# Group-norm attention on one core: where v, the maxima and the output projection stand in a pair's sixteen steps

**Trace summary.** The page is one execution under the profiler, slowest core; times in us unless marked ns, Lnnn a source line. Parts: engine busy times, 40 slices in busy tenths (PEclk is TensorE's granted clock), DMA queues, the critical chain, the costliest instruction groups (busy, mean ns, idle before and its releaser), DMA issues.

```text
span 3614.7 us, 100951 instructions
## 1 busy us (share of the span) xinstructions
PE 3326.0 (92%) x40720; PEld 2036.3 (56%) x40720; DVE 2251.6 (62%) x3988; ACT 2782.6 (77%) x4101; POOL 2560.9 (71%) x2236
## 2 busy tenths in 40 slices
PE   3889999999999999999999999999999999999997
PEld 2555555555555555555555555555555555555554
DVE  7666665666666665665666666565665656655552
ACT  4677878878777777878778778777778778778775
POOL 4577777767767777777777777777777777777675
PEclk7999999999999999999999999999999999999999
DMA  3577778779777777777777777777777877777674
GB/s 108 98 138 136 150 138 151 150 133 164 138 143 153 141 147 147 151 137 155 150 137 156 141 147 150 139 152 139 154 142 144 154 143 148 142 137 140 135 140 109
DMA packets 1342929, 512.91 MB, mean 142 GB/s; under 512 B 1242368, under 2 KB 1291520, under 8 KB 1342464
## 3 DMA queue, kind: packets, MB, share of 16 engines
q1 hardware_dynamic: 1342464, 506.45, 73.0%
HBM read 69.74 MB, written 33.55 MB: 29 GB/s over the span
## 4 chain that ended last, share of the span: by engine, by line
PE 84%; DVE 11%; issue 2%; ACT 1%; POOL 1%; DMA 0%; SPq 0%; DVEq 0%; ACTq 0%; POOLq 0%
PE G L452 16%; PE F L531 12%; PE G L580 9%; PE G L482 8%; PE M L494 7%; PE O L537 7%; PE O L539 6%; PE O L538 6%; PE S L511 6%; PE S L512 6%; DVE mx L963 5%; DVE vb L947 1%; DVE yb L1008 1%; DVE fmx L953 1%; DVE bnst L866 1%
## 5 line engine op out<-in xcount | busy, mean ns | idle before, releaser
L1268 POOL TENSOR_TENSOR plo<-p,phi 128x512 f16<-128x512 f32 x1024 | 1217.1, 1189 | 508.3 <-ACT p L762 503.6
L1275 POOL TENSOR_TENSOR flo<-f,fhi 128x512 f16<-128x512 f32 x1024 | 1165.6, 1159 | 480.8 <-ACT f L773 480.7
L963 DVE TENSOR_REDUCE mx<-M 128x1 f32<-128x512 f32 x1016 | 699.4, 688 | 553.7 <-PE M L494 551.6
L953 DVE TENSOR_REDUCE fmx<-F 128x1 f32<-128x1024 f32 x512 | 626.3, 1223 | 623.0 <-PE F L531 620.5
L762 ACT ACTIVATE phi<-S 128x512 f16<-128x512 f32 x1024 | 620.8, 606 | 495.6 <-PE S L512 495.5
L452 PE MATMUL G<-xh,wT 128*128 128x512 f16 x3072 | 748.4, 380 | 5.4 <-DVE xh L927 5.4
L762 ACT ACTIVATE p<-S 128x512 f32<-128x512 f32 x1024 | 622.3, 608 | 0.0
L771 ACT ACTIVATE fhi<-F,fbias 128x1024 f16<-128x1024 f32 x512 | 572.7, 1119 | 21.1 <-DVE fbias L955 21.1
L773 ACT ACTIVATE f<-F,fbias 128x1024 f32<-128x1024 f32 x512 | 577.0, 1127 | 0.0
L531 PE MATMUL F<-qk 128*128 128x512 f16 x2048 | 527.0, 380 | 6.2 <-ACT f L773 6.1
L482 PE MATMUL G<-wT,xh 128*128 128x128 f16 x6144 | 416.2, 219 | 88.3 <-DVE vb L947 87.9
(11 more groups left out here) (113 smaller groups left out, 5382.8 us busy)
## 6 DMA issues: line engine op xcount, KB each, us to landing
xin<-in_x_dram SPq DMA_DIRECT2D x64, 512.0 KB, 4.0
qk<-qkhi SPq DMA_DIRECT2D x256, 128.0 KB, 3.0
qk<-qkhi SPq DMA_DIRECT2D x512, 64.0 KB, 2.1
yb<-in_x_dram SPq DMA_DIRECT2D x60, 512.0 KB, 3.8
out_dram<-yb SPq DMA_DIRECT2D x60, 512.0 KB, 2.9
qk<-qklo SPq DMA_DIRECT2D x128, 128.0 KB, 2.8
qk<-qklo SPq DMA_DIRECT2D x256, 64.0 KB, 2.2
fhiT<-fhi SPq DMA_TRANSPOSE x512, 3.1
```

Source lines behind the costliest of these rows:

```text
L953: nc.vector.tensor_reduce(fmx[:, n % 2:n % 2 + 1], F[:, :], AX.X, ALU.max, negate=True).then_inc(f_max, 1)
L963: nc.vector.reduce_max(mx2[:, t, half:half + 1], bank[:, :], AX.X).then_inc(reduced, 1)
L1268: nc.gpsimd.tensor_tensor(plo[:, s % 2, :], p32[:, s % 2, :], phi[:, s % 2, :], ALU.subtract).then_inc(plo_done, 1)
L1275: lo = nc.gpsimd.tensor_tensor(flo[:, n % 2, cols], f32[:, cols], fhi[:, n % 2, cols], ALU.subtract)
```

**Starting point.**

| | us |
|---|---|
| median of 3 runs | 3614.84 |
| lowest and highest of them | 3614.47, 3616.22 |
| the profiled execution | 3616.45 |
| its span, first to last instruction | 3614.7 |
| busy: PE, ACT, POOL, DVE | 3326.0, 2782.6, 2560.9, 2251.6 |

**Task.**

```python
x_norm = group_norm32(x, gamma, beta)
qkv = jnp.einsum('oc,bchw->bohw', w_qkv, x_norm) + b_qkv[None, :, None, None]
q, k, v = jnp.split(qkv, 3, axis=1)          # each (b, 8, 64, 1024)
attn = jnp.einsum('bhdn,bhdm->bhnm', q, k) * d ** (-0.5)
attn = jax.nn.softmax(attn, axis=-1)
out = jnp.einsum('bhnm,bhdm->bhdn', attn, v).reshape(b, c, h, w)
proj = jnp.einsum('oc,bchw->bohw', w_proj, out) + b_proj[None, :, None, None]
return x + proj
```

**Modification.** Three tables are set anew and the loops over the tiles follow. Every step from 7 to 14 has two tiles of maxima, one at the head of the filled-in work and one at its end; before, step 8 had one, step 13 three, the others two. The second half of v starts at step 9 in place of step 8 (two, three and three parts at steps 9, 10 and 11). The second half of the output projection starts at step 12 in place of 11, with its other two parts at 13; in the first pair of a batch all three of its parts stand at step 13.

```diff
-        V_PARTS = {5: range(0, 2), 6: range(2, 6), 7: range(6, 8), 8: range(8, 9), 9: range(9, 11), 10: range(11, 13),
-                   11: range(13, 16)}
+        V_PARTS = {5: range(0, 2), 6: range(2, 6), 7: range(6, 8), 9: range(8, 10), 10: range(10, 13), 11: range(13, 16)}
         V_EVAC = {8: 0, 12: 1}
 
-        MAX_TILES = {7: (0, 1), 8: (2,), 9: (3, 4), 10: (5, 6), 11: (7, 8), 12: (9, 10), 13: (11, 12, 13), 14: (14, 15)}
+        MAX_TILES = {t: (2 * (t - 7), 2 * (t - 7) + 1) for t in range(7, 15)}
...
-        Y_PARTS = {7: ((0, 0),), 8: ((0, 1),), 9: ((0, 2),), 11: ((1, 0),), 12: ((1, 1),), 13: ((1, 2),)}
+        Y_PARTS = {7: ((0, 0),), 8: ((0, 1),), 9: ((0, 2),), 12: ((1, 0),), 13: ((1, 1), (1, 2))}
         Y_END = {10: 0, 14: 1}
 
-        Y_PARTS_FIRST = {7: ((0, 0),), 8: ((0, 1),), 11: ((0, 2),), 12: ((1, 0),), 13: ((1, 1), (1, 2))}
+        Y_PARTS_FIRST = {7: ((0, 0),), 8: ((0, 1),), 11: ((0, 2),), 13: ((1, 0), (1, 1), (1, 2))}
...
                         project_v(g + 1, part, G[0])
-                for i in tiles[1:-1]:
-                    max_tile(g + 1, i, M)
                 if 0 < b < BATCH:
...
-                for i in tiles[-1:] if len(tiles) > 1 else ():
+                for i in tiles[1:]:
                     max_tile(g + 1, i, M)
```

More of the change, by code:

```diff
@@ L1146, in _ @@
                     outputs(g - (t < PREVIOUS), *OUTPUTS[t])
-                for i in tiles[1:-1]:
-                    reduce_tile(g + 1, i, M)
                 if has_next and t in QK_EVAC:
```

**After the run.** Change in run time: -4.1%.

| | before | after |
|---|---|---|
| median of 4 runs, us | 3614.82 | 3465.03 |
| the profiled execution, us | 3616.45 | 3464.76 |
| its span, us | 3614.7 | 3463.0 |

The ratio is 0.9585, with a 95% interval of 0.9568 to 0.9601: 150 us less, where 137 were forecast. The granted clock is 0.99 in the profiled execution.

The account below looks back on a forecast made before the run. TensorE, with 84% of the chain, was taken as the bound, standing still because of VectorE. Gains of 35.8 + 95.0 + 6.4 = 137 us gave 3479 for the profiled execution and 3478 for the median, range 3442 to 3515.

Parts of the forecast that it names:

- The split of v: Step 8: six matmuls of v wait for a bank DVE still reads; 1.57 us a pair goes to 0 in step 9.
- A usual pair: Fourth pair of a batch, 14 of them: waits fall from 3.30 to 0.74 us, gain 2.56.
- Second pairs: Second pair of a batch, 15 of them: waits fall from 3.94 to 1.76 us, gain 2.18.
- Third pairs: Third pair of a batch, 15 of them: gain 1.68 us, with step 12's second tile waiting 0.97.
- First pairs: 15 pairs: the finish wait goes, 0.95 at step 12 and 0.81 at step 13 remain; 4.96 to 2.49, gain 2.47.
- Batch 0: Four pairs without output projection: waits fall from 5.30 to 3.69 us, gain 1.61 a pair.
- The late transposes: Step 11's third output part comes some 1.4 us earlier and may wait for transposed outputs: put at 0, worst 21 us.
- Slower: Rival: DVE becomes the limit of steps 8, 10 and 12, costing 161 us, 3639; chance 0.02.
- v only moves: Rival: part 8 waits in step 9 as long as in step 8, 88 us back, 3566; chance 0.03.
- it does nothing: Rival: the stalls removed were not PE's limit, so the time stays at 3615; chance 0.02.
- A longer rest of x: Rival: second pairs' step 10 gets as slow as third pairs' step 11, 3490, or 3514 at three places; chance 0.08.
- More than forecast: Rival: the new waits at steps 8, 9, 12 and 13 do not come, 47 us better, 3431; chance 0.07.

Follow-up runs that it names:

- the experiment that moved PE one step closer: In first pairs, v's last three parts moved from step 11 to 12 and that half's split from 12 to 13, against the changed kernel: 3448.40 us.

**Why the prediction was right.**

The range held the time, and the sign and the mechanism were those forecast. Step by step:

- *The split of v* was the largest term. It went to 0 at its new place (0.01 a pair); moving v alone is worth 115 us of 150.
- *A usual pair.* Step 8's 0.09 and step 12's 0.09 came as forecast; the first tile of steps 9 and 13 waits 0.17 for a forecast 0.20. "First tile of step 11 again 0.16" missed: it is 0.24, since tile 8, now first in its step, carries the wait for the query's parts. Moving that wait brought it to 0.15. By the prediction's own test (no more than 0.2 there) this step is wrong, by 0.04. That the fourth pairs gained 2.57 for a forecast 2.56 is in part luck, as the misses offset each other.
- *Second pairs.* The 0.80 of step 11 is 0.82. "0.47 in place of 0.09" at step 12 missed: 0.09, 15 x 0.38 = 6 us.
- *Third pairs.* The wait at step 12 is there, but 0.60 for the forecast 0.97: 15 x 0.37 = 6 us. (0.60 is a mean: 13 of the 15 wait 0.67, and the one in the last batch, which has no next image to split, 0.09.) The second pairs' 0.47 and this were mis-sized by the same two terms. I took 1.49 from the start of the row maxima to the next reduction, but there DVE stood idle for PE in between; with DVE busy it is 1031.39 - 1030.05 = 1.34. And the normalising and the rest of x took 0.80 and 1.42 for 0.88 and 1.52, as they met GpSimd at another moment.
- *First pairs.* 0.95 and 0.77 for 0.95 and 0.81.
- *Batch 0* gained 2.72 a pair for 1.61, but most of the excess is the clock's. In the profiled execution before, the granted clock is 0.97 over its first pair and 0.94 over its third: 3.4 and 6.8 us at 1.2 GHz, right behind waits of PE (2.30 for the split of v in the one, 1.70 and 0.96 for tiles of maxima in the other). After, all four pairs show 1.00. At 1.5 us for 3.4, as with the output projection alone, this is an estimated 4.5 of the 10.9 us. That leaves 1.6 a pair, the forecast as a mean; the single pairs gained between 1.15 and 5.37. Whether the change itself ended these stretches, or they fell elsewhere by chance, was not shown.
- *The late transposes*, put at 0, were 0.03 a first pair here, and 0.24 in the experiment that moved PE one step closer.
- *The rivals.* ScalarE took nothing over: PE waited for it 6.4 us in all. "Slower", "v only moves" and "it does nothing" fell. "A longer rest of x" did not come: step 11's first tile in second pairs waits 0.82 for a forecast 0.80. "More than forecast" named the right direction, but of the 15 us above the forecast in the profiled executions (152 for 137) 6 + 6 are the sizes above and 4 are batch 0, less 1 in first pairs; the 0.09 and 0.17 of steps 8 and 9 did come.
- *What GpSimd holds up.* The splits, which read PSUM, kept their 0.68. The rest of x and the normalising did not keep the durations of their rows, and the normalising, which has one SBUF input, is blocked as well (0.80 to 1.56 above). The Trainium skill, SBUF — State Buffer, "Who interferes with whom", exempts an instruction with at most one SBUF input only outside the 2-port modes, and counts the tensor-scalar form among those that can enter one. The trace agrees.

The effects do not add: the parts alone give 115 + 36 - 10 = 141 (of the 10, about 5 are the clock's), together 150, and v with the tiles 144 where they give 151 apart.

**What to carry to other kernels.**

A wait on a single buffer is priced by the round trip less the work in between, and it moves with that work: read the new cover at each place, and take the other engine's spacing from rows where it was busy throughout. The duration of a VectorE operation that GpSimd holds up is a property of the meeting and not of the operation, so a reordering that looks free on VectorE's own queue must be laid against GpSimd's timeline as well. A part that loses alone can pay beside another part, so test it in the company in which it will run. And a mean over pairs can hide a few pairs at the lower clock: look at the single pairs and at the granted clock before a wait is given the blame.

**What the runs showed of the hardware.**

A rest of x of 128 x 512 that starts while one of GpSimd's subtractions runs ends 0.55 us after it, whether that makes it 0.95 or 1.58 long. The normalising does the same, beside a memset on GpSimd too (two rows, 1.18 and 1.51 long). The holding up goes both ways: GpSimd's flo, two instructions in 2.27, took 2.41 to 2.72 where a rest of x stood ahead of or between them. Taking GpSimd's work away from one such place did not free it, as the next GpSimd instruction filled it. A second wait at the head of a matmul that is already late costs PE 0.08. And 3.4 us at a granted clock of 1.2 GHz, right behind bunched waits of PE, lengthened a pair by 1.5 us (56.7 for 55.15 with the output projection alone).
